# Inverting the softmax sums on a packed tile and spreading the inverses by transfers

### Which function is being tuned?

```python
n_head = 32
h = C // n_head
q, k, v = (proj(wq), proj(wk), proj(wv))
q = _apply_rope(q, sin, cos)
k = _apply_rope(k, sin, cos)
scores = jnp.einsum('bnth,bnsh->bnts', q, k) * (1.0 / math.sqrt(h))
causal = jnp.tril(jnp.ones((T, T), dtype=bool))
scores = jnp.where(causal, scores, -jnp.inf)
attn = jax.nn.softmax(scores, axis=-1)
out = jnp.einsum('bnts,bnsh->bnth', attn, v)
out = out.transpose(0, 2, 1, 3).reshape(B, T, C)
return jnp.einsum('btc,dc->btd', out, wo)
```

### What was edited?

For the first six of the eight pairs (`EP = NP - 2`), the read-back of the 16 equal rows of sums per head is replaced by a read-back of one row per head, folded so that a pair's sums fill a tile `sums` of 128 partitions x 32 numbers. VectorE inverts that tile in one instruction. The sync queue then stores the inverses to DRAM (`keep_inverse`, at the end of unit 2p + 3) and reads them back, each head's row to 16 partitions, into `den` (`spread_inverse`, at the start of unit 2p + 4, once the store has landed). GpSimd's product waits for that transfer in place of the reciprocals. The last two pairs stay as they were.

```diff
+        EP = NP - 2
+        sums = sb("sums", [P, 2, 2 * L // TT // TH])
...
                 heads = rows_dram[w % 2].rearrange("(c x r) t -> x c r t", x=2, r=HD)
-                for x, dst in enumerate((num, den)):
-                    sp.dma_start(dst[(w % 2) * HU * HD:(w % 2 + 1) * HU * HD, w // 2 % 2, :], heads[x]).then_inc(packed[w % 2], 16)
+                mine = slice((w % 2) * HU * HD, (w % 2 + 1) * HU * HD)
+                sp.dma_start(num[mine, w // 2 % 2, :], heads[0]).then_inc(packed[w % 2], 16)
+                if w // 2 < EP:
+                    one = rows_dram[w % 2].rearrange("(c k) (g e) -> k c g e", c=HU, e=L // HD)[HD]
+                    sp.dma_start(sums[mine, w // 2 % 2, :], one).then_inc(packed[w % 2], 16)
+                else:
+                    sp.dma_start(den[mine, w // 2 % 2, :], heads[1]).then_inc(packed[w % 2], 16)
+
+            def keep_inverse(p):
+
+                sp.wait_ge(inv_d, p + 1)
+                sp.dma_start(inv_dram[p].rearrange("h (g e) -> (h g) e", e=L // HD), sums[:, p % 2, :]).then_inc(inv_st, 16)
+
+            def spread_inverse(p):
+
+                sp.wait_ge(inv_st, 16 * (p + 1))
+                sp.dma_start(den[:, p % 2, :], inv_dram[p].unsqueeze(1).to_broadcast([2 * HU, HD, L])).then_inc(den_ld, 16)
...
             for v in range(NU):
+                if v % 2 == 0 and 4 <= v < 2 * EP + 4:
+                    spread_inverse((v - 4) // 2)
                 if v + 3 < NU:
                     load(v + 3)
...
                 if v:
                     pack(v - 1)
+                if v % 2 and 3 <= v < 2 * EP + 3:
+                    keep_inverse((v - 3) // 2)
...
             def divide(p):
 
-                pool.wait_ge(rden_d, TH * (p + 1))
+                if p < EP:
+                    pool.wait_ge(den_ld, 16 * (p + 1))
+                    for u in range(2):
+                        pool.wait_ge(packed[u], 16 * 2 * (p + 1))
+                else:
+                    pool.wait_ge(rden_d, TH * (p - EP + 1))
                 pool.tensor_tensor(num[:, p % 2, :], num[:, p % 2, :], den[:, p % 2, :], ALU.mult).then_inc(on_d, 1)
...
+            def invert_sums(p):
+
+                for u in range(2):
+                    dve.wait_ge(packed[u], 16 * 2 * (p + 1))
+                dve.reciprocal(sums[:, p % 2, :], sums[:, p % 2, :]).then_inc(inv_d, 1)
+
...
-                    if v % 2 and v >= 3 and s in (3, 5, 7, 9):
-                        invert((v - 3) // 2, (s - 3) // 2)
+                    if v % 2 and v >= 3:
+                        p = (v - 3) // 2
+                        if p < EP:
+                            if s == 3:
+                                invert_sums(p)
+                        elif s in (3, 5, 7, 9):
+                            invert(p, (s - 3) // 2)
```

More of the change, by code:

```diff
@@ L2175, in _, with final_phase @@
                 dve.tensor_copy(gT[:, i * P:(i + 1) * P], pl[0:NA, i % 2, 0:P]).then_inc(gT_d, 1)
-def final_phase(nc, q_stack, k_stack, V1, w_o, w_ab, wa, identb, maskb, QK, xT, s_acc, x1, V1_at, s_acc_at, x1_at, x1_dram, g_dram, g_ranks, rows_dram, out):
+def final_phase(nc, q_stack, k_stack, V1, w_o, w_ab, wa, identb, maskb, QK, xT, s_acc, x1, V1_at, s_acc_at, x1_at, x1_dram, g_dram, g_ranks, rows_dram, inv_dram, out):
     with ExitStack() as ctx:
@@ L2240, in final_phase @@
         packed = [sem("packed0"), sem("packed1")]
+        inv_d, inv_st, den_ld = sem("inv_d"), sem("inv_st"), sem("den_ld")
         st = [sem("st0"), sem("st1")]
@@ L2680, in divide_tile @@
             def divide_tile(t):
-                pool.wait_ge(rden_d, TH * (NP - 1) + t + 1)
+                pool.wait_ge(rden_d, TH * (NP - 1 - EP) + t + 1)
                 pool.tensor_tensor(num[:, 1, tile(t)], num[:, 1, tile(t)], den[:, 1, tile(t)], ALU.mult).then_inc(ont_d, 1)
@@ L2847, in build_program @@
     rows_dram = scratch("rows_dram", (2, P, L))
+    inv_dram = scratch("inv_dram", (HN * NB // (2 * HU) - 2, 2 * HU, L))
     x1_dram = scratch("x1_dram", (T, DM))
@@ L2876, in build_program @@
                 qkv_phase(nc, x1, x1_dram, wq, w_k, w_v, rot, cos, sin, w_r, xT, ident, V1, q_stack, k_stack, g_dram, QK, w_ab, wa, mask, identb, maskb)
-            final_phase(nc, q_stack, k_stack, V1, w_o, w_ab, wa, identb, maskb, QK, xT, s_acc, x1, V1_at, s_acc_at, x1_at, x1_dram, g_dram, g_ranks, rows_dram, out)
+            final_phase(nc, q_stack, k_stack, V1, w_o, w_ab, wa, identb, maskb, QK, xT, s_acc, x1, V1_at, s_acc_at, x1_at, x1_dram, g_dram, g_ranks, rows_dram, inv_dram, out)
 def layouts(d):
```

### What does the profiler show before the change?

One profiled execution on the slowest core, in us unless ns is written; L12 is line 12 of the kernel. 1 busy time (PEld: TensorE's weight loads), 2 busy tenths in 40 slices (PEclk: granted clock), 3 DMA queues, 4 the chain that ended last, 5 costly groups with the idle time before them and its releaser, 6 DMA issues. The chain is left out here.

```text
span 1529.5 us, 25175 instructions
## 1 busy us (share of the span) xinstructions
PE 1430.3 (94%) x8344; PEld 1074.3 (70%) x8344; DVE 1143.2 (75%) x1570; ACT 613.9 (40%) x1082; POOL 746.6 (49%) x666
## 2 busy tenths in 40 slices
PE   4699999999999999999999979999889989999998
PEld 3578877877787788788778857777756645445557
DVE  5798898888888988978988866455858556666652
ACT  4343443434434443444334313454433224555551
POOL 3166658577666766675676562323646000222240
PEclk9899999999999999999999998999989969999989
DMA  5233332233223333323333107898355544565222
GB/s 188 84 114 108 97 118 91 97 110 123 96 84 117 103 111 95 126 94 94 105 99 114 56 28 280 280 404 290 91 191 222 148 120 127 154 156 138 80 89 83
DMA packets 89844, 202.79 MB, mean 133 GB/s; under 512 B 13752, under 2 KB 15416, under 8 KB 89512
## 3 DMA queue, kind: packets, MB, share of 16 engines
q1 hardware_dynamic: 86008, 189.50, 38.2%
q0 software_dynamic: 3760, 12.32, 2.5%
HBM read 169.29 MB, written 36.19 MB: 134 GB/s over the span
## 5 line engine op out<-in xcount | busy, mean ns | idle before, releaser
L929 DVE SCALAR_TENSOR_TENSOR ss_cv<-ss_pp,ss_cpar,ss_cv 128x511 f32<-128x511 f32 (+2 forms) x288 | 214.3, 746 | 27.7 <-ACT ss_cv L779 20.2
L949 DVE TENSOR_TENSOR_SCAN ss_Lm<-ss_daz,ss_id 128x1024 f32<-128x1024 f32 x64 | 195.1, 3048 | 0.4
L72 PE MATMUL ss_pp<-xT,wx 128*128 128x512 f32 x384 | 159.4, 415 | 13.7 <-PEq L61 8.9
L73 PE MATMUL ss_pp<-xT,wx 128*128 128x512 f32 x384 | 151.2, 394 | 0.0
L74 PE MATMUL ss_pp<-xT,wx 128*128 128x512 f32 x384 | 151.0, 393 | 0.0
L2584 ACT ACTIVATE fi_PT<-fi_p 128x512 f32<-128x512 f32 x160 | 89.9, 595 | 114.4 <-PE fi_p L2402 114.4
L1097 POOL TENSOR_TENSOR ss_CD<-ss_din,ss_Cc 128x1024 f32<-128x1024 f32 x48 | 120.1, 2502 | 21.3 <-ACT ss_Cc L799 21.3
L1124 POOL TENSOR_TENSOR ss_rstd<-ss_var,ss_half 128x1 f32<-128x1 f32 x64 | 67.5, 1054 | 117.2 <-DVE ss_var L1008 116.8
L1111 POOL TENSOR_TENSOR ss_z<-ss_zf,ss_z 128x512 fp32r<-128x512 f32 x64 | 102.6, 1604 | 28.1 <-ACT ss_z L845 28.0
L72 PE MATMUL ss_pt<-ss_wo,ss_z 128*128 128x512 f32 x256 | 107.9, 421 | 2.3 <-POOL ss_z L1111 2.3
L779 ACT ACTIVATE ss_cv<-ss_pp,ss_cpar 128x512 f32<-128x512 f32 x96 | 74.0, 771 | 86.2 <-PE ss_pp L74 86.2
(11 more groups left out here) (387 smaller groups left out, 3596.5 us busy)
## 6 DMA issues: line engine op xcount, KB each, us to landing
ss_daz<-daz_dram SPq DMA_DIRECT2D x64, 512.0 KB, 3.7
ss_stage<-w_pieces SPq DMA_DIRECT2D x102, 256.0 KB
ss_din<-din_dram SPq DMA_DIRECT2D x48, 512.0 KB, 5.0
mo_raw_gu<-w_gu SPq DMA_DIRECT2D x34, 512.0 KB, 5.4
mo_raw_dn<-w_dn SPq DMA_DIRECT2D x35, 256.0 KB, 7.0
y_dram<-x SPq DMA_DIRECT2D x31, 256.0 KB, 5.8
QK<-q_stack SPq DMA_DIRECT2D x32, 192.0 KB, 4.3
QK<-k_stack SPq DMA_DIRECT2D x32, 192.0 KB, 5.7
```

Source lines behind the costliest of these rows:

```text
L72: pe.matmul(out, lhs[0], rhs[0], start=start, stop=False)
L73: pe.matmul(out, lhs[0], rhs[1], start=False, stop=False)
L929: dve.scalar_tensor_tensor(cv[:, m % 2, i:], pp[:, m % 2, :L - i], cpar[:, m, KC - 1 - i:KC - i], cv[:, m % 2, i:], ALU.mult, ALU.add).the ...
L949: dve.tensor_tensor_scan(Lm[:, j % 2, :], daz[:, j % 2, :], id8[:].rearrange("p h t -> p (h t)"), 0.0, ALU.mult, ALU.add).then_inc(scan, 1)
```

### How long did it take before?

| what | before |
|---|---|
| median of 3 runs | 1533.18 us (1529.74 to 1534.13) |
| the profiled execution: its own time | 1531.51 us |
| the profiled execution: span in the trace | 1529.5 us |
| busy, of the span: TensorE / VectorE / ScalarE / GpSimd | 1430.3 / 1143.2 / 613.9 / 746.6 us |
| 1310 to 1340 us, busy: TensorE / VectorE / ScalarE / GpSimd | 27.14 / 19.18 / 15.41 / 5.43 us of 30 |
| reciprocals of `den`, 128 x 128 each | 32, median 942 ns |
| products of `num` and `den`, 128 x 512 each | 7, median 1277 ns |
| store of a unit's rows to DRAM, issue to landing | median 2.0 us, at most 4.6 us |

### What happened to the run time?

Change in run time: +1.9%.

The changed kernel takes 1559.97 us (median of 4 runs, 1558.04 to 1561.23) against 1533.66 us before (4 runs): ratio 1.0192, 95% interval 1.0167 to 1.0217. It is 26 us slower. The two profiled executions (1529.5 and 1559.4 us) lie 29.9 us apart.

A forecast was written before the change was run, and what follows sets the result against it. The prediction took a round trip between TensorE, VectorE's maxima and ScalarE's exponentials as the bound, not VectorE's busy time. Its terms, 9 + 5 - 3 - 2 = 9 us more, gave 1542 us, range 1531 to 1556.

The forecast's parts named there:

- two savings: Whole kernel: 3 us from unit 13's shorter wait and 2 us from the reciprocals taken off VectorE.
- how late the inverses land: Unit 5: store at about 1327.0, read issued at 1329.2, landing about 1332.9; the product, begun at 1328.36 before, ends at 1334.2.
- 2.2 us a pair: Unit 5, taken for pairs 0 to 3: TensorE gets its bank at about 1335.3 where it wrote scores at 1333.10.
- 9 us for these four units: Pairs 0 to 3: TensorE's loss of 2.2 us at each pair, some 9 us together.
- unit 14: Pair 5: its product was already on the chain that ended last, so it loses the whole delay, about 5 us.
- 3 us saved in unit 13: Unit 13: a small read of sums and a short reciprocal take some 3 us from the 7.9 us wait.
- 2 us from the freed VectorE: First six pairs: most of the four 0.94 us reciprocals stood in gaps; removing them gives 0.4 us a pair, 2 us.
- slack for pair 4: Pair 4: rounded a unit later, so it has slack; no loss was counted for it.

### Why was the prediction wrong in size?

**Main cause.** The kernel became slower because the inverses now go to DRAM and back in a row, issued late in the queue, ahead of a product that ScalarE's in-order list waits for. With the same transfers issued earlier, and nothing else changed, the kernel took 1530.31 us beside 1529.39 us before; as the change was made it took 1559.97 beside 1533.66. The prediction named this mechanism and direction, and gave 14 us for it, 9 us after two savings; measured were 26 after them.

**Step that failed first: how late the inverses land.** The prediction put GpSimd's product of values and inverses 4.5 us later than before. The store of 16 KB was priced at 2 us, as the 256 KB row stores, and took 3.33 us; the broadcast read was priced at some 3.7 us and took 4.69, 4.37, 3.64 and 3.96. From ScalarE's copy of the value rows to the product it was 5.22 us before; 9.8 us were forecast, and 11.96, 11.59, 10.92 and 11.38 measured in the four pairs that ScalarE rounds in the same unit (4, 6, 8 and 10). TensorE, taken to lose 2.2 us a pair, waited 4.66, 4.32, 3.65 and 3.28 us there for ScalarE's exponentials, which stand behind the rounding. The Trainium skill, in "DMA: Bandwidth & Descriptors", section "Anatomy of one DMA — SWDGE (gpsimd) path", fits 2.0 us plus the bytes over 436 GB/s to transfers that GpSimd issues. As an estimate that makes 2.6 us for 256 KB and 2.04 us for 16 KB. The stores here are issued by the sync engine, and the traces have it the other way round: 2.0 us for the 256 KB row stores, 3.33 us for the 16 KB of inverses.

**Step that was missing: the clock behind the wait.** Behind the waits of 4.66 and 4.32 us TensorE worked for some 6 us at a granted clock of 0.50 (1.2 GHz), behind those of 3.65 and 3.28 us at 0.60 and 0.61 on the mean of 6 us. From one copy of the value rows to the next, the four units were 7.19, 6.81, 5.63 and 5.20 us longer than with the same transfers issued earlier, 24.8 us; the waits are 15.9 of it. No other wait of TensorE above 0.6 us stands in these units, so the 8.9 us left are put down to the low clock; no run set the clock apart. The prediction gave 9 us for these four units and had no term for the clock. "TensorE: Matmul & The Clock Gate" of the Trainium skill, section "What's actually happening", has the same two levels, with the lower one for an engine that was idle. The rows here agree (0.50 behind the waits, 1.00 ahead of them; 0.60 and 0.61 are means over both).

**Step too small: unit 14.** For the last changed pair, whose product was already on the chain that ended last, 5 us were forecast; the unit took 7.2 us more than before (11.61 to 18.80). There the store took 4.51 and the read 3.71 us, and TensorE stood 7.36 us:

```profile
1468.75 4.51 DMA inv_dram<-fi_sums
...
1473.28 3.71 DMA fi_den<-inv_dram
```

**Step that was wrong: 3 us saved in unit 13.** The prediction took the longest of VectorE's waits for the sums, 7.9 us, to lie in unit 13, and expected the smaller read of sums to take 3 us from it. The timeline of before puts it in unit 15, in a pair that the change leaves alone:

```profile
1462.48 3.39 DVE L2769 RECIPROCAL fi_den<-fi_den 128x128 f32<-128x128 f32 x4 [7.86 <-DMA fi_den<-rows_dram]
```

In unit 13 the wait was 1.45 us, and the unit went from 14.26 to 14.21 us: nothing was saved. A total of a waits view carries no place; the transfer that stood near it on the chain was a different event.

**Steps that held: 2 us from the freed VectorE, and slack for pair 4.** With the 24 reciprocals of the first six pairs left out and nothing in their place the kernel was 3.1 us faster (ratio 0.9977, 0.9959 to 0.9995). In the trace 1.8 us of it stand in units 4, 6, 8 and 14; the forecast of 0.4 us a pair fits units 4, 6 and 8 (0.37 to 0.39), while units 10 and 12 gained nothing. Pair 4, which is rounded a unit later and was said to have slack, lost nothing.

Together, in the traces: 24.8 us in units 4 to 10, 7.9 in unit 14 (10.94 to 18.80), 1.4 elsewhere (the rest of the copies' distance), less 2.8 for the reciprocals (206.1 to 203.3), is 31.3 us between the first and the last copy (206.1 to 237.4). Of the 22 us between that and the forecast 9, some 16 lie in units 4 to 10, 3 in unit 14 and 3 in the saving that did not come. The 31.3 us are more than the medians' 26.3, since the profiled execution of before was among its faster ones (1531.51 us), that of after among its slower (1561.23), and the work ahead of the units differed by 1.8 us.

### What carries over to other kernels?

Work taken from an engine that has gaps is worth only what stood without a gap behind it, here 3 us of 21; what the replacement adds in latency must fit between its producer and the first in-order engine that waits for it. Put each transfer of a round trip into the queue right behind what it needs, not behind the work that happens to come last in the list: two calls moved up were worth some 25 us here (1559.97 beside 1533.66 us, then 1530.31 beside 1529.39). And price a wait of TensorE with the slower stretch that follows it.

### What did the runs show of the hardware?

- A store of 16 KB out of 128 partitions (32 numbers each) took 3.3 us to land in units 3, 5 and 7 of the change (4.5 in unit 13), while stores of 256 KB took 2.0 us (median, at most 3.9). With the transfers early the same store took 4.1 to 5.3 us in units 3 to 9, with the DMA engines busy for 0.63 to 0.75 of that time, and 1.4 us in unit 13, with 0.08. In the change they were busy for 0.18 to 0.21 during the 3.3 us. Neither size nor load alone orders them; why was not tested.
- A short wait can bring TensorE's half clock: with the rounding one step later, waits of 2.05 and 2.69 us were followed by 0.50, one of 1.65 by 1.00, one of 1.24 by 0.55; with the rounding three steps later, one of 1.07 us was followed by 0.76 and then 0.50, and one of 1.13 us by 1.00. The wait's length alone does not order them.
